# Four scores and four maxima per block, two mixes behind them, and another use of the eight PSUM banks

## The diff under test

One block of `attend` is now four scores and four maxima, then two mixes. Scores lead by 1 instead of 3. All mixes of all heads go to bank 7, so the next head's first mix waits until ScalarE has copied the head before. The maxima have four banks instead of three. The shift, the totals and the turned totals no longer have banks of their own; they take places in the ring of the three score banks, in an order fixed at build time. ScalarE copies the turned totals to SBUF, and VectorE normalises from there, one head later than before.

```diff
+LUMPS = SCORES // 4
+LEAD = 1
+MAX_RING = 4
+        def ring_order():
+            order = [(0, SHIFT_AT)]
+            for head in range(H):
+                for n in range(SCORES):
+                    order.append((head, n))
+                    if n == LEAD + 11 and head < H - 1:
+                        order.append((head + 1, SHIFT_AT))
+                    if n == LEAD + 7 and head and head % HQ == 0:
+                        order.append((head // HQ - 1, TOTALS_AT))
+                    if n == LEAD - 1 and head > HQ and head % HQ == 1:
+                        order.append((head // HQ - 1, TURNED_AT))
+            return {what: place for place, what in enumerate(order)}
+        def ring_bank(p):
+            return bank((p + 2) % RING)
+        mix_bank = 7
+        def max_bank(k):
+            return bank((5, 6, 4, 3)[k % MAX_RING])
...
             def maxima(layer, head, k, halves=range(2), aside=0):
...
-                    if NMAX * g0 + k >= RING:
-                        pe.wait_ge(max_part, NMAX * g0 + k - RING + 1)
+                    if NMAX * g0 + k >= MAX_RING:
+                        pe.wait_ge(max_part, NMAX * g0 + k - MAX_RING + 1)
...
+            def ring_free(p):
+                if p >= RING:
+                    pe.wait_ge(ring_read, p - RING + 1)
...
             def mix(layer, head, g):
                 g0 = H * layer + head
-                pe.wait_ge(probs, SCORES * g0 + 2 * (g + 1))
+                pe.wait_ge(ring_read, place(layer, head, 2 * g + 1) + 1)
                 if g == 0:
                     pe.wait_ge(v_staged, g0 + 1)
-                    if g0 % HQ == 1 and g0 > HQ:
-                        pe.wait_ge(head_done, g0 // HQ)
+                    if g0:
+                        pe.wait_ge(o_sb, g0)
...
             def attend(layer, head):
                 left = H - 1 - head
-                for g in range(GROUPS):
-                    for i in range(2):
-                        d, k = divmod(AHEAD + 2 * g + i, NMAX)
-                        d += 1
-                        e, n = divmod(RING + 2 * g + i, SCORES)
+                settle = head % HQ == 0 and head >= 1
+                for l in range(LUMPS):
+                    for i in range(4):
+                        d, k = divmod(AHEAD + 4 * l + i, NMAX)
+                        e, n = divmod(LEAD + 4 * l + i, SCORES)
                         if left >= e:
-                            score(layer, head + e, n, (head + d, k) if left >= d else None)
-                    if head == 0 and g == 0:
-                        for _ in range(3):
-                            mm(psum[:, head_bank(H * layer + 1), T:2 * T], to_stack[:, 0, 0, :], to_stack[:, 0, 0:2, :])
-                    if g >= 1:
-                        mix(layer, head, g - 1)
+                            score(layer, head + e, n, (head + 1 + d, k) if left >= 1 + d else None)
+                    if l >= 1:
+                        mix(layer, head, 2 * l - 2)
+                        mix(layer, head, 2 * l - 1)
                     elif head >= 1:
+                        mix(layer, head - 1, GROUPS - 2)
                         mix(layer, head - 1, GROUPS - 1)
-                    if g == 4 and left >= 1:
+                    else:
+                        for _ in range(8):
+                            mm(psum[:, mix_bank, T:2 * T], to_stack[:, 0, 0, :], to_stack[:, 0, 0:2, :])
+                    if l == 1 and settle:
+                        totals(layer, head // HQ - 1)
+                    if l == 2 and left >= 1:
                         shift(layer, head + 1)
-                    if head % HQ == 0 and head >= 1:
-                        b = (H * layer + head) // HQ - 1
-                        if g == 2:
-                            totals(b)
-                        if g == 6:
-                            pe.wait_ge(shift_sb[0], H * layer + head + 2)
-                            turn_totals(b)
+                    if l == 3 and settle:
+                        turn_totals(layer, head // HQ - 1)
...
-                for n in range(RING):
+                for n in range(LEAD):
                     score(layer, 0, n)
```

More of the change, by code:

```diff
@@ L92, in bank, with place @@
             return psum[:, b, 0:width]
[L94 to L104, removed]
+        SHIFT_AT, TOTALS_AT, TURNED_AT = SCORES, SCORES + 1, SCORES + 2
+        def ring_order():
[10 more added lines that the diff above has]
+            return {what: place for place, what in enumerate(order)}
+        PLACES = ring_order()
+        def place(layer, n, what):
+            return len(PLACES) * layer + PLACES[n, what]
+        def ring_bank(p):
[3 more added lines that the diff above has]
+            return bank((5, 6, 4, 3)[k % MAX_RING])
         def pair(b):
@@ L286, in perceiver @@
         shift_ps = sem("shift_ps")
-        shift_sb = [sem(f"shift_sb{side}") for side in range(2)]
+        shift_up = sem("shift_up")
         scored = sem("scored")
-        probs = sem("probs")
+        ring_read = sem("ring_read")
         mixed = sem("mixed")
@@ L574, in copy_shift @@
                 pool.wait_ge(v_staged, H * layer + head + 1)
-                pool.wait_ge(shift_sb[0], H * layer + head + 1)
-                nc.gpsimd.tensor_copy(qst[r:r + 2, head, :], qst[SHIFT:LOW, head, :]).then_inc(shift_sb[1], 1)
+                pool.wait_ge(ring_read, place(layer, head, SHIFT_AT) + 1)
+                nc.gpsimd.tensor_copy(qst[r:r + 2, head, :], qst[SHIFT:LOW, head, :]).then_inc(shift_up, 1)
             def attention(layer):
@@ L582, in attention @@
                         if layer + it + u:
-                            pool.wait_ge(shift_sb[1], H * layer + NBUF * it + u)
+                            pool.wait_ge(shift_up, H * layer + NBUF * it + u)
                         stage_values(layer, it, u)
@@ L592, in _ @@
             pool.wait_ge(v_staged, LAYERS * H)
-            pool.wait_ge(shift_sb[1], LAYERS * H)
+            pool.wait_ge(shift_up, LAYERS * H)
             pool.wait_ge(in_e[0], 16 * PIECES)
@@ L662, in _, with head @@
                     chunk(it, u)
-            def head(layer, it, u):
-                first = isinstance(it, int) and it == 0 and u == 0
-                g0 = H * layer + 4 * it + u
+            def head(layer, head):
+                g0 = H * layer + head
                 for n in range(SCORES):
@@ L669, in head, with stack_shift @@
                     g = n // 2
-                    if n % 2 == 0 and not (isinstance(g0, int) and GROUPS * g0 + g < NBUF):
+                    if n % 2 == 0 and GROUPS * g0 + g >= NBUF:
                         act.wait_ge(mixed, GROUPS * g0 + g - NBUF + 1)
-                    nc.scalar.activation(pbuf[:, g % NBUF, n % 2 * BANK:(n % 2 + 1) * BANK], score_bank(g0, n),
-                                         ACT.Exp, scale=SCALE).then_inc(probs, 1)
-                    if n == 4 and not first:
-                        finish(g0 - 1)
[L677 to L684, removed]
+                    nc.scalar.activation(pbuf[:, g % NBUF, n % 2 * BANK:(n % 2 + 1) * BANK],
+                                         ring_bank(place(layer, head, n)), ACT.Exp, scale=SCALE).then_inc(ring_read, 1)
+                    if n == LEAD - 1 and head > HQ and head % HQ == 1:
+                        copy_turned(layer, head // HQ - 1)
+                    if n == LEAD + 3 and head:
+                        finish(g0 - 1)
+                    if n == LEAD + 7 and head and head % HQ == 0:
+                        copy_totals(layer, head // HQ - 1)
+                    if n == LEAD + 11 and head < H - 1:
+                        stack_shift(layer, head + 1)
+            def stack_shift(layer, head):
+                act.wait_ge(shift_ps, H * layer + head + 1)
+                nc.scalar.copy(qst[SHIFT:LOW, head, :],
+                               ring_bank(place(layer, head, SHIFT_AT))[SHIFT:LOW, 0:T]).then_inc(ring_read, 1)
             def finish(g0):
@@ L690, in finish, with copy_totals, copy_turned, copy_last_totals @@
                     act.wait_ge(o_ps, g0 // HQ)
[L691 to L698, removed]
+                nc.scalar.copy(osb[:, g0 % HQ, :], bank(mix_bank, T)).then_inc(o_sb, 1)
+            def copy_totals(layer, b):
+                b0 = H // HQ * layer + b
+                act.wait_ge(o_ps, b0 + 1)
+                if b0 >= 1:
+                    act.wait_ge(head_done, b0)
+                nc.scalar.copy(o_turn[:], ring_bank(place(layer, b, TOTALS_AT))[:, 0:T]).then_inc(ring_read, 1)
+            def copy_turned(layer, b):
+                act.wait_ge(o_turn_ps, H // HQ * layer + b + 1)
+                nc.scalar.copy(o_turn[:], ring_bank(place(layer, b, TURNED_AT))[:, 0:T]).then_inc(ring_read, 1)
+            def copy_last_totals(layer):
+                b0 = H // HQ * (layer + 1) - 1
+                act.wait_ge(o_ps, b0 + 1)
+                act.wait_ge(head_done, b0)
+                nc.scalar.copy(o_turn[:], bank(mix_bank, T)).then_inc(o_turn_sb, 1)
```

(157 more changed lines are left out.)

## The program it belongs to

```python
q = (query @ Wq).reshape(b, nq, H, HD).transpose(0, 2, 1, 3)
k = (key @ Wk).reshape(b, nk, H, HD).transpose(0, 2, 1, 3)
v = (value @ Wv).reshape(b, nk, H, HD).transpose(0, 2, 1, 3)
attn = jnp.einsum('bhqd,bhkd->bhqk', q, k) * SCALE
attn = jax.nn.softmax(attn, axis=-1)
x = jnp.einsum('bhqk,bhkd->bhqd', attn, v)
```

## Baseline

| what | value |
|---|---|
| time, median of 3 runs | 676.85 us (673.5 to 677.77) |
| profiled execution, its own time | 676.7 us |
| span of its profile | 675.0 us |
| TensorE, matmul busy | 648.5 us, 96% of the span |
| VectorE busy | 510.0 us, 76% |
| ScalarE busy | 411.5 us, 61% |
| GpSimd busy | 49.7 us, 7% |
| mean granted TensorE clock | 0.977 |
| row maxima on VectorE (512) | 320.7 us, 684 ns each |
| exponentials on ScalarE (512) | 274.0 us, 604 ns each |

### Its profile

The page is one execution under the profiler, slowest core; times in us unless marked ns, Lnnn a source line. Parts: engine busy times, 40 slices in busy tenths (PEclk is TensorE's granted clock), DMA queues, the critical chain, the costliest instruction groups (busy, mean ns, idle before and its releaser), DMA issues.

```text
span 675.0 us, 15381 instructions
## 1 busy us (share of the span) xinstructions
PE 648.5 (96%) x6072; PEld 443.9 (66%) x6072; DVE 510.0 (76%) x1001; ACT 411.5 (61%) x781; POOL 49.7 (7%) x96
## 2 busy tenths in 40 slices
PE   7999998999999999997999999999999998989997
PEld 6888887655555555545767655555555465789997
DVE  5565654879999999935458799999999245867884
ACT  3423234168988888891412688888888922456662
POOL 3000000001100010000000000010000600000000
PEclk9999999969999999999899799999999999989999
DMA  6475679703414335687000134234240020115520
GB/s 225 178 259 199 227 195 293 132 17 79 96 49 95 82 63 103 143 237 138 1 0 1 30 68 95 70 75 94 49 96 1 2 93 2 30 64 187 185 95 17
DMA packets 40025, 68.58 MB, mean 102 GB/s; under 512 B 12176, under 2 KB 23064, under 8 KB 36888
## 3 DMA queue, kind: packets, MB, share of 16 engines
q1 hardware_dynamic: 39960, 67.68, 37.0%
HBM read 50.50 MB, written 17.04 MB: 100 GB/s over the span
## 4 chain that ended last, share of the span: by engine, by line
PE 89%; DVE 7%; ACT 2%; issue 1%; POOL 0%; DVEq 0%; POOLq 0%
PE psum L1288 86%; PE psum L1316 1%; DVE stats L857 1%; DVE mx L982 1%; DVE expert_lo L1211 1%; DVE x L1063 1%; PE psum L1490 0%; ACT qst L704 0%; PE psum L1351 0%; ACT pbuf L673 0%; DVE arena L1144 0%; DVE w_rows L1217 0%; DVE y L886 0%; DVE pbuf L1104 0%; ACT hT L617 0%
## 5 line engine op out<-in xcount | busy, mean ns | idle before, releaser
L982 DVE TENSOR_REDUCE mx<-psum 128x1 f32<-128x512 f32 x512 | 320.7, 684 | 22.6 <-PE psum L1288 20.5
L673 ACT ACTIVATE pbuf<-psum 128x512 f32<-128x512 f32 x512 | 274.0, 604 | 39.2 <-PE psum L1288 25.9
L1288 PEld LDWEIGHTS psum<-qst,kst 50*128 50x128 f32 x1024 | 138.8, 189 | 104.8 <-ACT pbuf L673 89.1
L1288 PE MATMUL psum<-kst,qst 50*128 50x256 f32 x1024 | 206.6, 315 | 0.2 <-ACT qst L704 0.2
L1288 PE MATMUL psum<-qst,kst 50*128 50x256 f32 x1024 | 197.0, 313 | 1.1 <-ACT pbuf L673 0.7
L1288 PE MATMUL psum<-pbuf,vst 128*17 128x256 f32 x2048 | 162.1, 390 | 0.0
L1288 PEld LDWEIGHTS psum<-kst,qst 50*128 50x128 f32 x1024 | 144.3, 189 | 1.2 <-ACT qst L704 0.4
L1288 PEld LDWEIGHTS psum<-pbuf,vst 128*17 128x17 f32 x2048 | 34.5, 95 | 35.4 <-issue 1.3
L1288 PE MATMUL psum<-to_stack 64*128 64x256 f32 (+2 forms) x227 | 51.0, 360 | 0.8 <-ACT qst L704 0.2
L1288 PEld LDWEIGHTS psum<-to_stack 64*128 64x128 f32 (+1 forms) x227 | 35.2, 197 | 10.7 <-DVE mx L982 3.9
L652 ACT ACTIVATE arena<-psum,zero_col 128x512 fp32r<-128x512 f32 x16 | 11.0, 690 | 43.4 <-PE psum L1288 43.4
(11 more groups left out here) (215 smaller groups left out, 844.8 us busy)
## 6 DMA issues: line engine op xcount, KB each, us to landing
k_parts<-arena SPq DMA_DIRECT2D x16, 1024.0 KB, 4.9
kst<-k_parts SPq DMA_DIRECT2D x64, 256.0 KB, 4.6
kst<-k_parts SPq DMA_DIRECT2D x64, 128.0 KB, 4.7
pbuf<-in_ctx SPq DMA_DIRECT2D x8, 512.0 KB, 4.4
expert_raw<-in_L_ffn_gate_w SPq DMA_DIRECT2D x4, 512.0 KB, 4.3
expert_raw<-in_L_ffn_up_w SPq DMA_DIRECT2D x4, 512.0 KB, 5.2
expert_raw<-in_L_ffn_down_w SPq DMA_DIRECT2D x4, 512.0 KB, 6.0
pbuf<-in_L_ffn_gate_w SPq DMA_DIRECT2D x4, 512.0 KB, 4.0
```

What stands on the lines that cost most here:

```text
L673: nc.scalar.activation(pbuf[:, g % NBUF, n % 2 * BANK:(n % 2 + 1) * BANK], score_bank(g0, n), ACT.Exp, scale=SCALE).then_inc(probs, 1)
L982: nc.vector.tensor_reduce(mx[:, u % 2, k:k + 1], max_bank(g0, k), AX.X, ALU.max).then_inc(max_part, 1)
L1288: return nc.tensor.matmul(o, lhsT, rhs, start=start, stop=stop, **k)
```

## A guess before measuring

The prediction took VectorE to bound the kernel in the two cross-attentions. Its terms, -3.5 us at heads with totals, -2.5 at the attention starts and +2.5 in the tails, summed to -3.5: 673.5 us, range 665 to 683.

## On the chip

The kernel now needs 2.0% more time.

The changed kernel took 689.87 us (median of 4 runs, 686.67 to 692.18), the kernel before, run beside it, 676.81 us: a ratio of 1.0196, with a 95% interval of 1.0142 to 1.025. It is slower by about 13 us. The granted clock falls for some time in some executions and not in others (its mean was 0.98 to 0.993 in these four runs), so a few microseconds of such a difference need not be the kernel's. The profiled execution took 692.18 us, its span is 690.5 us.

A forecast was written before the change was run, and what follows sets the result against it.

The forecast's parts named there:

- the head can't fall below VectorE's 10.2: In the cross-attentions, a head was held to VectorE's pace of 10.2 us, 16 maxima (9.99) and three small steps.
- nearly all slack: In the cross-attentions, removing every second TensorE turn between score products and mixes was to gain almost nothing, VectorE being the floor.
- the 9 that the prediction gave TensorE: TensorE's time for a head, 10.2 us, might become about 9 with half of the gaps before mixes gone.
- The 0.67 us from a block's first score to its mixes: In each block, 0.67 us passing between first score and mixes was taken as a gap; half of these gaps would go.
- The fourth bank of maxima and totals read from SBUF: In every fourth head, where totals are turned, these were to cover VectorE's 0.58 us wait, six times: -3.5 us.
- At the start of the attentions: Fewer scores ahead and more fill might save a third of some 8 us lost there in both layers: -2.5 us.
- The tails: At each attention's end, two more exponentials (0.51 us each) and a later pair of mixes, from the smaller lead: +2.5 us.
- the way to the other side: Loop through ScalarE and TensorE, 2.3 us, may pass VectorE's pace by 0.3 us a head: +10, 687 us; slower chance 0.22.

## Looking back

### Why the prediction was wrong

The forecast was 673.5 us, no change to speak of, with 665 to 683 as its range; the kernel took 689.87. The main cause is a wait that the change itself makes: with four scores in a block and three banks in their ring, TensorE's fourth score waits for ScalarE's exponential of the first score of the same block, and this stands in series with the block's two mixes. In the trace after it is a loop of 2.60 us (mixes 0.98, first score 0.54, its exponential 0.65, the rest of the block 0.43), where two blocks before took 2.46; a head went from 10.20 to 10.76 us. With that exponential alone cut to half its columns the loop fell to 2.40 us, a head from 10.76 to 9.92 and the kernel to 661.46 us; with the fourth exponential cut in the same way a head took 10.64 us and the kernel 688.39; with the block put back to two scores and all else as changed it took 672.14, against 671.31 before.

The Trainium skill's page "Perfetto Trace Analysis", section "Optimization Strategy", says that the same gap repeating on the engine that should be saturated can mean that there isn't enough SBUF or PSUM for the next tile. The trace agrees: the gap ahead of the fourth score is 0.20 to 0.22 us in the matmuls of one block after the other, and 0.27 where no maxima are left.

Point by point:

- The prediction held that "the head can't fall below VectorE's 10.2". That is wrong. VectorE looked full (9.87 of 10 us), and 14 maxima in 8.74 us looked back to back, but with the exponential shortened 14 took 8.47 us, the single one no shorter (0.68 us in both). So the merged row held small waits. By the spacing of its mixes TensorE rather set the pace before: the eight blocks of a head took 1.22 to 1.47 us each and add up to its 10.20. Fewer turns between products and mixes may thus have had something to give, and the prediction called it nearly all slack. How much is open: the 0.28 us a head of the run with the shortened exponential come with an eighth of ScalarE's columns left out, and 9.92 is far from the 9 that the prediction gave TensorE.
- The 0.67 us from a block's first score to its mixes, which the prediction read as a gap between turns, is the products at work: in the kernel before they start at 203.61, 203.83, 203.96 and 204.08 us, two side by side, and only the last 0.20 us up to the mixes at 204.28 is a turn.
- The fourth bank of maxima and totals read from SBUF were to save 3.5 us, 0.58 at each of six heads with totals. In the changed kernel they saved nothing: such a head took 11.24 us before and 11.57 after. With the block put back it took 10.96, 0.28 less than before, so about half of the forecast was there and the loop ate it.
- At the start of the attentions 2.5 us were forecast, a third of what was taken to be lost there. In the profiled executions 4.66 and 3.34 us came back, as the clock stayed at 1.00. That is not shown to be the change's doing, as the last section says, and may be luck.
- The tails, from the last maximum to the reciprocal of the last sums, were to cost 2.5 us in all, for the smaller lead. They cost 6.05. With the block put back the first cost 1.13, which is the forecast's size; but with four banks for the scores and the same lead it cost nothing (15.84 us against 15.95). So the price is not the lead's alone: it hangs on the ring, and most of it is the loop.
- The step that failed and decides is the price of the loop. The prediction named it as the way to the other side, 0.3 us a head and 687 us in all, but put nothing for it into its sum, as it held the loop to be 2.3 us against 2.5 for four maxima. It had the wrong path: from the first mixes to the fourth exponential, on to the first, then to the fourth score. In the trace after that way is 0.75 us to the fourth exponential, about 0.51 to the next one (five took 2.56 us before), and the same 0.65 and 0.43: 2.34 us, close to its 2.3. But the first exponential follows another chain: both mixes, one after the other, then the turn back to scores, then the first score, 0.98 + 0.54 us, and that is the longer way by a quarter of a microsecond: 2.60 us, and 0.56 us a head instead of 0.3. The wait of the fourth exponential for the mixes is there, but only in the block with the shift does it decide, for 0.12 us a head. The heads between the third and the last, in which the clock stood at 1.00 before and after, took 6.66 + 6.63 us longer in the two attentions; with the block put back they took 1.17 and 1.21 us less than before.

### What to carry to other kernels

If a block of in-order work becomes longer than the ring of buffers that it fills, the reader's latency moves into the block: write the loop down step by step, with everything that the engine does in order between two visits to the same buffer, and compare it with the pace that it has to keep. A bank given to one of two rings of equal need is taken from the other. An engine that is busy 9.87 of 10 us isn't shown to bound it: look whether its rows of many instructions take longer than the same rows where nothing holds them.

### What the runs showed that was not expected

The turn between score products and mixes has a price that can be read. In the trace after, the last products of a block start 0.20 to 0.21 us before the mixes, while products with no wait between them follow each other at 0.11 to 0.12 us. The Trainium skill's page "TensorEngine Tiling (Array Packing)", section "Key Properties", says that a change of tiling mode drains TensorE. The trace agrees in that a block of four with both its mixes took 2.40 us where the first exponential was shortened, and two blocks of two, with one turn more each way, 2.46. How much of the 0.20 us is the drain no run separates. Whether VectorE or the loop sets the 9.92 us a head of the run with the shortened exponential stays open: its VectorE timeline shows no gap within the 14 maxima of a head, and its blocks still last as long as the loop's four steps.

The clock at the start of the attentions was worth more than forecast. In the profiled execution before it was 0.57 in the mean from 136 to 148 us; after, 1.00 from 134 to 148, though TensorE was busy 13.13 of 14 us there and 11.55 of 12 before. Three edits act there (one score ahead instead of three, eight products of fill instead of three, a fourth bank of maxima), and none was tried alone. That they kept the clock up isn't shown. The kernel before, with nothing changed, ran from 667.59 us at a mean clock of 0.992 to 677.02 us at 0.977; these 9 us are about what the profiled one lost at its two starts, so in some executions it may have kept its clock there too. And in the profiled runs of the four variants of the changed kernel, of which three have all three edits, the mean from 130 to 150 us was 0.91, between the 0.74 before and the 1.00 after.

So the 13 us between the medians seem to hold some luck of the clock. Runs of like mean clock lie further apart: five of the kernel before, at 0.992, took 667.59 to 667.87 us, one of the changed kernel, at 0.993, took 687.6. These 20 us are about the 13.29 us of the heads and the 6.05 of the tails. A mean doesn't say where the clock fell, so this is an estimate.
